# Graph attention kernel: the value sum's tile work spread over its steps, the score stage unrolled, one-hot rows built on ScalarE

## The edit

In the score stage the loops are unrolled, two steps' products share a bank and one VectorE multiply, the reduction comes one unit later, and the one-hot rows are made one step at a time, two units (of four steps) ahead. In the value stage the one-hot rows leave VectorE: ScalarE makes (iota - destination) squared for each step and then the positive part of one less that, for four steps at a time, in a ring of 16 rows. The division of the slice softmax also moves from VectorE to ScalarE (eight instructions). The second feed-forward product goes to the spare half of the transposes' bank, and the pieces of the tile work get new steps: the feed-forward work earlier, the slice projections later and one matmul to a step, the token sum at step 44 of the tile in place of 32.

```diff
-    NU = STEPS // 4
-    psT = [m.ps[4], m.ps[5]]
+    U = 4
+    NU = (ETILES + NT - 1) // U
+    psT = m.ps[4:6]
+    slot = lambda st: m.rows[:, st % (4 * U), :]
...
+            for u in range(NU):
                 s.wait_ge(turned, u + 1)
-                s.wait_ge(keys, u * 4 + 1)
-                s.activation(oht[:, w].rearrange("p k e -> p (k e)"), psT[w][:, :], ACT.Copy).then_inc(turn_out, 1)
-
...
+            for st in range(NU * U):
+                if st >= BATCH:
+                    g.wait_ge(mult, (st - BATCH) // 2 + 1)
...
+            def turn(u):
+                pe.wait_ge(onehot, U * (u + 1))
+                if u >= 2:
+                    pe.wait_ge(turn_out, u - 1)
+                for k in range(U):
+                    mm = pe.transpose(psT[u % 2][:, k * P:(k + 1) * P], slot(U * u + k), m.ident[:, :])
+                mm.then_inc(turned, 1)
+
+            turn(0)
+            for u in range(NU):
+                if u + 1 < NU:
+                    turn(u + 1)
+                win = window_values(nc, m.win[0:1, U * u:U * u + U], mybir.EngineType.PE)
+                for j in range(2):
+                    p = 2 * u + j
+                    if p >= 4:
+                        pe.wait_ge(mult, p - 3)
+                    for k in range(2):
+                        mm = pe.matmul(m.ps[p % 4][:, k * D:(k + 1) * D], oht[:, u % 2, 2 * j + k, :], at(m.AGG3, win[2 * j + k])[:, 0:D],
+                                       start=True, stop=True)
+                    mm.then_inc(keys, 1)
...
+            def columns(u):
+                if u >= 4:
+                    v.wait_ge(turned, u - 3)
+                for st in range(U * u, U * u + U):
+                    v.tensor_scalar(slot(st), m.iota[:, :], m.TDR[:, st:st + 1], None, ALU.is_equal).then_inc(onehot, 1)
+
+            def multiply(p):
+                u, st = p // 2, 2 * p
+                v.wait_ge(keys, p + 1)
+                for i in range(2):
+                    v.wait_ge(landed[(st + i) % BATCH], 16 * ((st + i) // BATCH + 1))
+                if u >= 2:
+                    v.wait_ge(reduced, u - 1)
+                v.tensor_tensor(pr[:, u % 2, 2 * (p % 2):2 * (p % 2) + 2, :].rearrange("p k d -> p (k d)"), m.ps[p % 4][:, :],
+                                m.G[:, st % BATCH * D:(st % BATCH + 2) * D], ALU.mult).then_inc(mult, 1)
+
+            def reduce(u):
+                v.wait_ge(mult, 2 * u + 2)
+                v.tensor_reduce(sc3[:, U * u:U * u + U, :].rearrange("p s h -> p (s h)"),
+                                pr[:, u % 2].rearrange("p k (h e) -> p (k h) e", h=H), AX, ALU.add).then_inc(reduced, 1)
+
+            columns(0)
+            columns(1)
+            for u in range(NU):
+                if u + 2 < NU:
+                    columns(u + 2)
+                multiply(2 * u)
+                if u:
+                    reduce(u - 1)
+                multiply(2 * u + 1)
+            reduce(NU - 1)
...
-    END = (NT + 2) * SPI
+    END = NT * SPI + 46
 
     def places(st):
 
-        return [(st // SPI - 1 - j, st % SPI + j * SPI) for j in range(2) if 0 <= st // SPI - 1 - j < NT]
+        return [(st // SPI - 1 - j, st % SPI + j * SPI) for j in range(3) if 0 <= st // SPI - 1 - j < NT]
...
+            def distances(u):
+
+                if u >= 4:
+                    a.wait_ge(summed, members(u - 4)[-1] + 1)
+                for st in members(u):
+                    a.activation(m.rows[:, st % (4 * U), :], m.iota[:, :], ACT.Square, scale=-1.0, bias=m.TDR[:, st:st + 1]).then_inc(squared, 1)
+
+            def rows(u):
+                k = u % 4 * U
+                a.wait_ge(squared, U * (u + 1))
+                a.activation(m.rows[:, k:k + U, :], m.rows[:, k:k + U, :], ACT.Relu, scale=-1.0, bias=1.0).then_inc(onehot, 1)
+
+            distances(0)
+            rows(0)
+            distances(1)
...
+                if st % U == 1 and st // U + 1 < NU:
+                    rows(st // U + 1)
+                if st % U == 3 and st // U + 2 < NU:
+                    distances(st // U + 2)
...
-                    if u == 24:
+                    if u == 23:
...
-                    if u == 26:
+                    if u == 34:
...
-                    if u == 28:
+                    if u == 39:
...
+                    if u == 41:
+                        a.wait_ge(divisor, i + 1)
+                        if i >= 2:
+                            a.wait_ge(w_out[i % 2], 16 * (i // 2))
+                            a.wait_ge(tok, i - 1)
+                        for h in range(H):
+                            a.activation(e.wst[:, i % 2, h * G:(h + 1) * G], lg3[:, h, :], ACT.Copy, scale=s_.sm[:, h:h + 1]).then_inc(made, 1)
...
-                v.tensor_tensor(e.x3[:, k, :], psA[:, 0:D], e.xb[:, k, :], ALU.add).then_inc(y_read, 1)
+                v.tensor_tensor(e.x3[:, k, :], psT[:, D:2 * D], e.xb[:, k, :], ALU.add).then_inc(y_read, 1)
...
-            def weights(i, t):
-                k = i % 2
+            def divisors(i, t):
                 v.wait_ge(exp_out, H * (i + 1))
+                if i:
+                    v.wait_ge(made, H * i)
                 v.tensor_reduce(s_.sm, lg3, AX, ALU.add).then_inc(quot, 1)
-                v.wait_ge(quot, 3 * i + 1)
+                v.wait_ge(quot, 2 * i + 1)
                 v.reciprocal(s_.sm, s_.sm).then_inc(quot, 1)
-                v.wait_ge(quot, 3 * i + 2)
-                v.tensor_scalar(s_.sm, s_.sm, col(m.valid, t), None, ALU.mult).then_inc(quot, 1)
-                v.wait_ge(quot, 3 * i + 3)
-                if i >= 2:
-                    v.wait_ge(w_out[k], 16 * (i // 2))
-                    v.wait_ge(tok, i - 1)
-                v.tensor_tensor(e.wst[:, k, :].rearrange("p (h g) -> p h g", h=H), lg3,
-                                s_.sm.unsqueeze(2).broadcast_to([P, H, G]), ALU.mult).then_inc(made, 1)
+                v.wait_ge(quot, 2 * i + 2)
+                v.tensor_scalar(s_.sm, s_.sm, col(m.valid, t), None, ALU.mult).then_inc(divisor, 1)
 
             v.memset(fx2, 1.0).then_inc(init, 1)
-            onehot_chunk(v, m, 0, summed, onehot)
...
-                    if r in (6, 6 + QUEUE):
-                        c = st // SPI * 2 + (r > 6) + 1
-                        if c < 2 * NT:
-                            onehot_chunk(v, m, c, summed, onehot)
...
+                    if u == 18:
+                        joined(i)
                     if u == 20:
-                        joined(i)
-                    if u == 22:
                         scales(i, 1, mv2, rs2, nm2, sd2, dev2, norm2)
-                    if u == 28:
+                    if u == 37:
                         shift(i)
-                    if u == 30:
-                        weights(i, home[i])
+                    if u == 40:
+                        divisors(i, home[i])
...
-                    if r in (0, QUEUE):
-                        pe.wait_ge(onehot, st // SPI * 2 + (r > 0) + 1)
+                    pe.wait_ge(onehot, u + 1)
                     pe.wait_ge(weighed, u + 1)
                     pe.wait_ge(pcols, u + 1)
                     if st >= len(sums):
                         pe.wait_ge(added, st - len(sums) + 1)
-                    pe.matmul(sums[st % len(sums)][:, 0:AW], m.OH[:, int(r >= QUEUE), r % QUEUE, :], m.GS[:, st % BATCH, 0:AW], start=True, stop=True).then_inc(summed, 1)
+                    pe.matmul(sums[st % len(sums)][:, 0:AW], m.rows[:, st % (4 * U), :], m.GS[:, st % BATCH, 0:AW], start=True, stop=True).then_inc(summed, 1)
                 for i, u in reversed(places(st)):
-                    if u == 9:
+                    if u == 3:
                         pe.wait_ge(zed1, i + 1)
                         if i:
-                            pe.wait_ge(turn2_read, i)
+                            pe.wait_ge(turn2_read, i - 1)
+                            pe.wait_ge(y_read, i)
                         for c in range(C2):
                             mm = pe.transpose(psT[:, c * P:(c + 1) * P], e.hs[:, c * P:(c + 1) * P], m.ident[:, :])
                         mm.then_inc(turned1, 1)
-                    if u in (11, 12, 13, 14):
-                        h = (u - 11) // 2
-                        if u == 11:
+                    if u in (6, 7, 8, 9):
+                        h = (u - 6) // 2
+                        if u == 6:
                             if i == 0:
                                 pe.wait_ge(loaded, 16 * NLOADS)
                             pe.wait_ge(turn1_read, 2 * i + 2)
+                            if i >= 2:
+                                pe.wait_ge(fx_out, i - 1)
                             if i:
-                                pe.wait_ge(fx_out, i)
-                        if u == 13 and i:
-                            pe.wait_ge(exp_out, H * i)
-                        for f in (2 * (u - 11), 2 * (u - 11) + 1):
+                                pe.wait_ge(gelu, F * i - 4)
+                        if u == 8:
```

(108 more changed lines are left out.)

4 lines of the change are left out of this document (removed).

## The computation

```python
qkv = (h @ Wqkv + bqkv).reshape(n, 3, H, DH)          # h = layernorm(triplet_h)
q, k, v = qkv[:, 0] * SCALE, qkv[:, 1], qkv[:, 2]
scores = jnp.einsum('ehd,ehd->eh', q[src], k[dst])     # one score per edge and head
...                                                    # e = exp(scores - segment max)
he = (v[src] * sa[:, :, None]).reshape(-1, D)          # sa = e / segment sum of e
agg = jax.ops.segment_sum(he, dst, num_segments=n)
x = triplet_h + agg
y = layernorm(x, ln_res_g, ln_res_b)
x = x + gelu(y @ W_in + b_in) @ W_out + b_out          # D -> 4D -> D
...                                                    # triplet_h added again, then layernorm
fx_mid = x @ W_fx + b_fx                               # slice attention
slice_weights = softmax((x_mid @ W_slice + b_slice) / temp)   # 8 heads x 64 slices
slice_token = jnp.einsum('bhnc,bhng->bhgc', fx_mid, slice_weights)
```

## The kernel as it stood

| | us |
|---|---|
| median of 3 runs | 6739.22 (6739.0 to 6742.94) |
| profiled execution, time | 6733.46 |
| profiled execution, span | 6731.6 |
| TensorE busy / VectorE busy / ScalarE busy / GpSimd busy | 5163.5 / 3696.5 / 2036.4 / 3415.2 |

### Its profile

How to read it: one execution, slowest core, us unless ns; L and a number is a source line. 1 busy time by engine, 2 the same in 40 slices (tenths; PEclk the granted TensorE clock), 3 DMA queues, 4 the chain that set the end, 5 groups by cost and what they waited for, 6 DMA issues and landing times. The chain is left out here.

```text
span 6731.6 us, 73759 instructions
## 1 busy us (share of the span) xinstructions
PE 5163.5 (77%) x18824; PEld 3314.9 (49%) x18825; DVE 3696.5 (55%) x8481; ACT 2036.4 (30%) x4626; POOL 3415.2 (51%) x3404
## 2 busy tenths in 40 slices
PE   0499999999998888887547666666058888888876
PEld 0244445555554666666424444444035555555545
DVE  2522215555554666666476666666566666666642
ACT  0133335555553333333212111111013333333331
POOL 0000007777775766666304777777145555555520
PEclk9999999999999888888778888888568888888879
DMA  4233346666664333333333333333333333333314
GB/s 135 80 149 150 147 165 182 194 192 195 191 195 156 104 101 101 101 102 102 66 106 113 98 98 98 99 98 99 41 88 92 93 92 91 94 92 92 94 51 147
DMA packets 354334, 788.39 MB, mean 117 GB/s; under 512 B 85798, under 2 KB 179010, under 8 KB 353602
## 3 DMA queue, kind: packets, MB, share of 16 engines
q0 software_dynamic: 160960, 438.39, 23.4%
q1 hardware_dynamic: 193026, 345.99, 15.2%
HBM read 513.71 MB, written 270.39 MB: 116 GB/s over the span
## 5 line engine op out<-in xcount | busy, mean ns | idle before, releaser
L673 POOL DMA_INDIRECT G<-hrel,TCI x1666 | 1640.9, 985 | 1514.2 <-POOLq L569 870.1
L724 DVE TENSOR_TENSOR R<-bank,R 128x257 f32 (+2 forms) x2498 | 1064.0, 426 | 1168.8 <-PE bank L716 350.9
L551 PE MATMUL bank<-R,SC 128*128 128x512 f32 x3136 | 1432.7, 595 | 4.1 <-ACT SC L801 2.1
L1654 POOL DMA_INDIRECT G<-vt,TSI x832 | 891.4, 1071 | 836.8 <-DVE GS L1727 431.0
L1388 POOL DMA_INDIRECT G<-qt,TSI x832 | 855.1, 1028 | 552.5 <-DVEq L1422 299.2
L551 PEld LDWEIGHTS bank<-R,SC 128*128 128x128 f32 x3136 | 589.2, 190 | 567.0 <-issue 525.1
L1856 PE MATMUL bank<-GS,OH 128*128 128x264 f32 x1664 | 624.4, 478 | 207.1 <-DVE R L724 194.8
L1406 PE MATMUL bank<-R,GS 128*128 x1664 | 624.1, 498 | 177.3 <-DVE R L1433 162.4
L1088 PE MATMUL bank<-G,OH 128*128 128x256 f32 x1666 | 557.3, 449 | 240.7 <-DVE R L724 215.7
L1433 DVE TENSOR_TENSOR R<-bank,G 128x256 f32<-128x256 f32 x832 | 341.5, 421 | 384.9 <-DMA G<-qt,TSI 295.4
L1406 PEld LDWEIGHTS bank<-R,GS 128*128 128x128 f32 x1664 | 345.3, 237 | 403.7 <-issue 368.7
(11 more groups left out here) (396 smaller groups left out, 6519.0 us busy)
## 6 DMA issues: line engine op xcount, KB each, us to landing
hrel<-SC SPq DMA_DIRECT2D x392, 512.0 KB, 2.8
G<-hrel,TCI POOLq DMA_INDIRECT x1666, 2.8
G<-qt,TSI POOLq DMA_INDIRECT x832, 2.8
G<-vt,TSI POOLq DMA_INDIRECT x832, 2.8
x<-R SPq DMA_DIRECT2D x2, 6272.0 KB, 20.0
R<-x SPq DMA_DIRECT2D x98, 128.0 KB, 2.8
wsl<-R SPq DMA_DIRECT2D x49, 256.0 KB, 2.1
R<-wsl SPq DMA_DIRECT2D x49, 256.0 KB, 2.8
```

The lines of the kernel that those rows point to most:

```text
L551: last = pe.matmul(bank[:, :], ht[:, k, c, :], wt[:, c, 2 * p:2 * p + 2, :].rearrange("p r o -> p (r o)"), start=(c == 0), stop=(c == 1))
L673: g.indirect_dma_start(m.G[:, (s % BATCH) * D:(s % BATCH + 1) * D], None, rows, bass.IndirectOffsetOnAxis(ap=m.TCI[:, s:s + 1], axis=0)).t ...
L724: v.tensor_tensor(acc, banks[s % len(banks)][:, 0:width], acc, ALU.add).then_inc(added, 1)
L1654: g.indirect_dma_start(g8[:, st % BATCH, :], None, m.vt, bass.IndirectOffsetOnAxis(ap=m.TSI[:, st:st + 1], axis=0)).then_inc(landed[st % B ...
```

## Measured

Change in run time: -3.0%.

| | us |
|---|---|
| before, median of 4 runs | 6741.08 (6739.0 to 6744.33) |
| after, median of 4 runs | 6537.76 (6532.03 to 6539.01) |
| ratio after to before | 0.9696, 95% interval 0.968 to 0.9713 |

A forecast was written before the change was run, and what follows sets the result against it. The prediction took VectorE's adds, which TensorE's sums await, to bound the value stage, and gathers the score stage. 130 us of waits back, plus 15 from the scores, less 10 for end steps: 6739 - 135 = 6604 us, range 6490 to 6715.

The forecast's parts named there:

- 130 of returned waits: Value stage: of 175 us that TensorE's summing matmul waits for VectorE's adds, some 130 us were expected back.
- twelve more steps at the end: End of the kernel: twelve more steps were expected to cost 10 us.
- 15 us from the score stage: Score stage: unrolling was taken to win 15 us, out of at most 34 us of gathers' waits for VectorE.
- Relief of VectorE: Value stage: one-hot chunk (1.36 us) and slice weights (0.69 us) stand ahead of adds; the change takes some 3 us a tile off.
- Pieces that block the sum for less long: Value stage: TensorE's tile work is cut into pieces that block the sum for less long; no separate size given.
- the floor: Value stage: TensorE's own work stays, so its 26.6 us a tile is the least a tile can take.
- held by gathers: Score stage: paced by gathers, 151 in 200 us, 1.325 us each, of which 1.028 is busy and 0.26 issue.
- capped the stage's gain at 34 us: Score stage: gathers wait 0.04 us each for VectorE, 34 us over the stage; unrolling can win no more.
- 1.028 us a gather: Score stage: the busy part of each gather's 1.325 us.
- ScalarE as the pace: Value stage: in-order ScalarE delivers one-hot rows late; 33.5 us a tile would make about 6840 us; chance of slower 0.12.
- 22 were forecast as likelier: Value stage: ScalarE's work after the change, likelier 22 us of a tile's 31.5 us, so it fits.
- upper bound of 28: Value stage: ScalarE's 12.4 us a tile plus at most 12.6 for one-hot rows and 3 for copies, 28 us of 31.5.

## Looking back

### Why the prediction was right on the time, and wrong on the reasons

The forecast was 6604 us, in a range of 6490 to 6715; measured were 6537.76. The forecast added up 120 us from the value stage (130 of returned waits, less 10 for twelve more steps at the end) and 15 us from the score stage. The value stage gave 137 us, for the larger part not for the reasons forecast, and the score stage 68 us, by a mechanism for which the forecast had no term. That the total fell into the range is in part luck. The twelve more steps cost about 2 us in place of 10: from the last gather to the end it is 268.7 us before and 270.7 after.

**The main cause, behind the value stage's two thirds of the gain, is where the tile work stands, above all the slice chain (projections, softmax, token sum).** With the one-hot rows put back on VectorE and the new places kept, the value stage took 1379 us, against 1533 before: the gain does not need the move of the rows. A run that moved only the slice chain back beside the next tile's feed-forward products took the stage from 1373 to 1516 us, though the one-hot rows and the division were on ScalarE, the feed-forward pieces early and the second product in its own bank.

What the place does is seen best where one tile ends. Behind a tile's last add VectorE works on the softmax quotient and then stands some 2.15 us as "issue", where the kernel has it load the window numbers of the next adds (that the load takes this time isn't shown). TensorE can go on with sums only as far as its three banks reach. Before, its tile work ended on step 1 of the next tile and began again on step 7. The timeline of before (start, duration, engine, line, operation; in brackets the idle time):

```profile
5727.19 0.17 DVE L1736 TENSOR_SCALAR small<-R 128x8 f32 x1 [0.16 <-DVE R L724]
...
5729.61 0.15 DVE L1751 TENSOR_SCALAR small<-small 128x1 f32<-128x1 f32 x1
5729.76 0.61 PE L1856 MATMUL bank<-GS,OH 128*128 128x264 f32 x2
...
5731.91 0.43 DVE L724 TENSOR_TENSOR R<-bank,R 128x264 f32 x1 [2.15 <-issue]
...
5732.49 3.98 PE L1856 MATMUL bank<-GS,OH 128*128 128x264 f32 x8 [2.12 <-DVE R L724]
...
5735.11 0.41 DVE L1765 TENSOR_TENSOR R<-bank,R 128x256 f32<-128x256 f32 x1
...
5737.46 0.68 PE L1856 MATMUL bank<-GS,OH 128*128 128x264 f32 x2 [0.99 <-DVE R L724]
```

VectorE starts the quotient at 5727.19 us and adds again at 5731.91; TensorE waits 2.12 us for that add, and 0.99 us once more behind the residual join (5735.11). After, step 4 alone has no tile work of TensorE, and the slice projections stand beside the quotient:

```profile
5708.34 0.31 DVE L1765 TENSOR_SCALAR small<-R 128x8 f32 x1 [0.16 <-DVE R L724]
...
5708.66 1.12 PE L1932 MATMUL bank<-R,ones 1*128 1x512 f32 x2
...
5709.71 0.71 PE L1874 MATMUL bank<-GS,OH 128*128 128x264 f32 x2
...
5710.15 0.43 DVE L1776 BATCH_NORM_STATS2 small<-R 128x6 f32<-128x256 f32 x1
...
5710.26 1.02 PE L1935 MATMUL bank<-R 128*128 128x512 f32 x2
...
5711.56 1.02 PE L1935 MATMUL bank<-R 128*128 128x512 f32 x2
...
5713.13 0.43 DVE L724 TENSOR_TENSOR R<-bank,R 128x264 f32 x1 [2.15 <-issue]
...
5713.71 0.68 PE L1874 MATMUL bank<-GS,OH 128*128 128x264 f32 x2 [1.13 <-DVE R L724]
```

VectorE is away as long as before, but TensorE goes on with a sum and a projection in turn and waits 1.13 us. As a mean of 32 tiles of each trace, TensorE's wait for the add at this place fell from 2.08 us a tile to 0.94; behind the join it hardly changed (1.00 and 0.86). With the slice chain moved back it rose to 4.79, from 0.37 in the same kernel with the chain late.

The run with the slice chain moved back does not bring back the kernel before. TensorE then idles 6.7 us a tile, against 5.0 before, and is busy for 24.4 us, against 26.4 before; and by estimate some 59 of its 143 us come from the softmax divisors, which stand behind the quotient there. So it is shown that the gain hangs on the place of the slice chain, and that a wait at the tile's end shrank with it; how the 137 us split over the single places isn't shown, and the slice chain alone was not moved in the kernel before.

**"Relief of VectorE" was the wrong reason.** The forecast said that the one-hot chunk and the slice weights stand ahead of the adds that free TensorE's banks, and that taking some 3 us a tile off VectorE would give the waits back. VectorE's work did fall by about 3 us a tile (from 132.6 us for 108 steps to 127.2 us for 120, times 17). But with the rows put back on VectorE in the new order the value stage was faster, 1379 against 1396 us, and with the division put back it was the same, 1398 us. With the rows alone moved in the old order the stage gained 35 of the 137 us, and TensorE waited no less for adds (0.23 us a step, against 0.21 before).

**"Pieces that block the sum for less long" was wrong too.** With both projections bunched again on one step each, at the late place, the value stage took 1373 us, 22 less than with one matmul to a step.

**The term of 130 us for returned waits was mis-sized, and another was left out.** TensorE's wait for an add fell from 0.21 us a step to 0.10 (61.8 us over 595 steps), which over 832 steps is 88 us, not 130. And TensorE's busy time was not the floor that the forecast took it for (26.6 us a tile in its words, 26.5 by its rows): the same instructions took 26.4 us a tile before (841.36 us for 542 steps) and 24.7 after (867.10 for 596), which is 81 us over the stage. Two thirds of that are the first slice projection, 3.13 us a tile before (100.0 us for 32 tiles), 2.04 after (71.5 us for 35) and 1.88 with the slice chain moved back (62.0 us for 33):

```profile
L1900 PE MATMUL bank<-R 128*128 128x512 f32 x128 | 100.0, 928 | 0.0
...
L1927 PE MATMUL bank<-R 128*128 128x512 f32 x140 | 71.5, 592 | 0.0
...
L1926 PE MATMUL bank<-R 128*128 128x512 f32 x132 | 62.0, 592 | 0.0
```

Before, 86 of 120 of its instructions between 5200 and 6150 us ran in microseconds granted less than 0.75; after, none of 132, and with the slice chain moved back none of 123. In one such stretch of before TensorE waited 1.74 us for an add, did three sums and a pair of transposes, and then the projection at a granted clock of 0.50, the level of 1.2 GHz:

```profile
5706.85 0.68 PE L1856 MATMUL bank<-GS,OH 128*128 128x264 f32 x2 [1.74 <-DVE R L724]
...
5710.25 2.94 PE L1900 MATMUL bank<-R 128*128 128x512 f32 x4
```

```profile
5710.00:5711.00 1.00, 1.00 (x3) 0.48 (x2) 1.00 (x2) 0.00 (x0) 1.00 (x1) 0.50 0.44 131
```

The last row gives busy us (x instructions) of PE, PEld, DVE, ACT and POOL, then granted clock, DMA share and GB/s. Of 800 single microseconds between 5200 and 6000 us, 176 were granted 0.50 before and 138 after; the mean over 5200 to 6200 us rose from 0.86 to 0.89. What brought this part stays open, and it isn't the place of the slice chain: with that moved back the clock was 0.89 and TensorE busy for 24.4 us a tile, and with the rows alone moved in the old order 0.90 and 25.5 us. Waits for ScalarE take some of it back: 69 us in 1000, against 45 before.

**The score stage was held by gathers, as forecast, but the gather's mean of 1.03 us was no constant.** The forecast capped the stage's gain at 34 us, the wait for VectorE, and took 1.028 us a gather as fixed. Before, the median gather took 0.947 us; one in eight took 1.6 us, each time beside the compare that made eight one-hot rows from two SBUF inputs. Replacing that compare alone with eight single-row compares in the old loop brought the stage from 1107 to 1041 us and the kernel to 6666.42 us against 6732.97; putting a compare of two SBUF inputs back into the unrolled stage brought it from 1039 to 1101 us. The step that failed is reading a mean as a price: 0.95 busy and 0.30 issue is 1.25 us a gather, and 831 intervals of that are the 1039 us measured. Unrolling and pairing gave next to nothing, 2 to 7 us. Nor is it the length of VectorE's instruction: in the kernel with the single-row compares the reduction, with one SBUF input, took 1.22 us each time, as long as the old compare, and no gather took more than 1.054 us.

```profile
L1437 DVE TENSOR_REDUCE SC<-R 128x1024 f32 x190 | 231.8, 1220 | 28.4 <-DVE R L1434 7.9
```

**The strongest way to the slower side, ScalarE as the pace, did not come**, though its direction shows: ScalarE went from 12.4 to 20.5 us a tile (717.82 us for 596 steps), where 22 were forecast as likelier, of the 28.5 that a tile now takes. The forecast's upper bound of 28 counted eight instructions for four steps; the change has five, four of 0.408 us and one of 0.637 us, 9.6 us a tile in place of 12.6. Having the one-hot rows there costs the new order 16 us, by one trace each.

### What to carry to other kernels

Where two engines work in fixed orders and hand work to each other at every step, try putting the extra work of one on the steps where the other has its own extra work: here moving one chain off those steps cost 143 us of a 1500 us stage, with the same instructions (some 59 of them, by estimate, from work that came to stand behind the other engine's own), and moving work between engines was worth 35 us at most. Read the spread of an instruction (median and longest), not only its mean: here a long gather every eighth time was the print of another engine's instruction. Before taking work off a busy engine, check in the trace that its wait is one of load and not of order.

### What was not expected of the hardware

A gather issued by GpSimd took 0.95 us alone and up to 1.81 us beside a VectorE compare of two SBUF inputs (score stage); beside a compare of one SBUF input with a column of scalars the longest took 1.05 us, and beside a multiply with one input in PSUM 1.02 us in the changed kernel. The squares and positive parts on ScalarE brought no table loads: there are three a tile before and after.
